# Mask constants over a loop's batches, self-attentions in two halves, and 18 unread matmuls before a top-k cross-attention's chunks

## The diff under test

- The GpSimd constants (three triangular masks, two sets of head selectors, an order matrix) are made in five pieces, one in each of the first layer's loop passes 1 to 5, between `scaled` and `shift`; before, all stood ahead of the loop.
- The self-attention of block 1 projects, scores, shifts, exponentiates, normalises, transposes and copies heads in two halves of 128x256, in other PSUM banks. Its unread matmuls between the value product and the last head product (3 and 1) are gone.
- The self-attentions of blocks 2 and 3 do the same from the scores on; their two reciprocals become one over both banks. In block 3 the `1 - y` moves from a VectorE operation into ScalarE's copy of the transposes.
- Before the first tile's chunks in the top-k cross-attention, 18 unread matmuls instead of 14.
- The router of the last layer counts and masks in six VectorE operations where there were nine to ten, and ScalarE's hand-placed table load ahead of the last self-attention is left out.

```diff
     def pool(e):                       # layer_l0_cross
         key_fold(0)
         scaled(0)
-        g.pool_masks(e)
         for b in range(B - 1):
             key_fold(b + 1)
             scaled(b + 1)
+            if b >= 1:
+                g.pool_masks(b - 1)    # 0..2: a triangular mask each, 3: heads, 4: orders, fold
             shift(b)

     def pe(e):                         # layer_l1_self
-        for n, (bank, w) in (("b_q", (0, wqT)), ("b_k", (1, wkT))):
-            for j in range(8): ...
-        (16 score matmuls)
-        for i in range(2):
-            t.matmul(g.ps[:, 2 + i, :], g.xnT, wvT[...])
-        fill(g, 3, 0)
-        pe_T(e, f["b_P"])
-        fill(g, 1, 0)
+        project(0)
+        project(1)
+        products(0)
+        products(1)
+        for i in range(2):
+            t.matmul(g.ps[:, i, :], g.xnT, wvT[...])
+        pe_T(e, f["b_P0"], 0)
+        pe_T(e, f["b_P1"], 1)
...
-        (16 matmuls of weights by values)
+        weighted(0)
+        weighted(1).then_inc(f["b_o"].sem, 1)
         fill(g, 1, 0)

     def dve(e):                        # layer_l1_self; each of these on 128x256
+        keys(0); keys(1)
+        shifted(0); shifted(1)
+        normed(0)
+        v.tensor_copy(V[:, 0:BANK], g.ps[:, 0, :])
+        normed(1)

     def act(e):                        # narrow_self, blocks 2 and 3
-            ln(a.activation(sm, sm, ACT.Tanh))
-            a.activation(sm, sm, ACT.Square)
-        a.activation(pT, g.ps[:, 6, :]..., ACT.Copy)
+        for half in range(2):
+            ...
+                ln(a.activation(part, part, ACT.Tanh))
+                a.activation(part, part, ACT.Square)
+        for half in range(2):
+            ...                        # block 2: Copy; block 3:
+                i = a.activation(dst, src, ACT.Identity, scale=-1.0, bias=1.0)
     def dve(e):
-            v.tensor_scalar(sm, sm, -1.0, 1.0, ALU.mult, ALU.add)

     def pe(e):                         # layer_l3_cross
         e.wait_ge(f["k_late0"].sem, f["k_late0"](1))
-        fill(g, 14, 2)
+        fill(g, 18, 2)

     def dve(e):                        # layer_l3_moe, the router
+        ln(v.tensor_tensor(level, vb, va, ALU.is_equal))
+        v.tensor_tensor(above, vb, va, ALU.is_gt)
+        ln(v.tensor_tensor(level, level, g.before, ALU.mult))
+        ln(v.tensor_reduce(se, beats, AX.X, ALU.add))
+        ln(v.scalar_tensor_tensor(out=ew, in0=se, scalar=2.0, in1=ew, op0=ALU.is_lt, op1=ALU.mult, accum_out=zs))

-                    if i > 3:
+                    if i > 3 and i != 11:
                         table(g)
```

More of the change, by code:

```diff
@@ L185, in pool, with pool_lower, pool_heads @@
         e.wait_ge(f["consts"].sem, f["consts"](1))
-    def pool_masks(e):
+    def pool_lower(dst, keep, fill):
         ln, p = g.link["pool"], nc.gpsimd
[L191 to L196, removed]
+        for half in range(2):
+            t = g.scratch if half else dst
+            ln(p.memset(t, keep))
+            ln(p.affine_select(out=t, in_=t, compare_op=ALU.is_ge, fill=fill, base=-S * half, pattern=[[-1, S]], channel_multiplier=1))
+        ln(p.tensor_copy(dst[64:128, :], g.scratch[64:128, :]))
+    def pool_heads():
+        ln, p = g.link["pool"], nc.gpsimd
         ln(p.memset(g.head_of, 1.0))
@@ L203, in pool_masks, with pool_orders @@
         ln(p.tensor_tensor(g.of4, g.of4, g.head_of[:, 12:16], ALU.add))
+    def pool_orders():
+        ln, p = g.link["pool"], nc.gpsimd
         ln(p.memset(g.before, 1.0))
@@ L208, in pool_masks @@
         ln(p.memset(g.cr_lo[:, :, DC:DC + 1], 0.0))
+    def pool_masks(i):
+        if i == 0:
+            pool_lower(g.causal, 0.0, NEG)
+        elif i == 1:
+            pool_lower(g.tri_mul, 1.0, 0.0)
+        elif i == 2:
+            pool_lower(g.tri_add, 0.0, -10000.0)
+        elif i == 3:
+            pool_heads()
+        elif i == 4:
+            pool_orders()
     def pool_late(e):
@@ L1693, in layer_l2_cross, with turned_weights, pe_T @@
     return cross_attention(g, 6, "l2x", "l2x_bo")
-def turned_weights(g, tmp, done, bank):
+def turned_weights(g, tmp, done, banks):
     sm = tmp.take(512).rearrange("p (j k) -> p j k", k=S)
     pT = tmp.take(512).rearrange("p (t n) -> p t n", n=P)
-    def pe_T(e, ready):
+    def pe_T(e, ready, half):
         e.wait_ge(ready.sem, ready(1))
-        for t in range(4):
-            i = g.nc.tensor.transpose(g.ps[:, bank, P * t:P * t + P], sm[:, 2 * t:2 * t + 2, :].rearrange("p j k -> p (j k)"), g.ident)
-        i.then_inc(done.sem, 1)
+        for t in range(2):
+            at = 4 * half + 2 * t
+            i = g.nc.tensor.transpose(g.ps[:, banks[half], P * t:P * t + P], sm[:, at:at + 2, :].rearrange("p j k -> p (j k)"), g.ident)
+        i.then_inc(done[half].sem, 1)
     return sm, pT, pe_T
@@ L1720, in layer_l1_self @@
     ln1 = own_layernorm(g, twice=True)
[L1721 to L1724, removed]
+    f = steps(g, flags(g, x_done=1), products="b_q0 b_k0 b_q1 b_k1 b_s0 b_s1 b_v0 b_v1 b_o b_y", rows_T="b_PT0 b_PT1",
+              dve_step="b_kT0 b_kT1 b_shift0 b_shift1 b_P0 b_v0_sb b_P1 b_oT", act_step="b_qT0 b_qT1 b_exp0 b_exp1 b_PT_sb0 b_v1_sb b_PT_sb1")
+    sm, pT, pe_T = turned_weights(g, tmp, [f["b_PT0"], f["b_PT1"]], (5, 7))
+    HALF = BANK // 2
+    cols = [slice(HALF * i, HALF * i + HALF) for i in range(2)]
+    scores = [g.ps[:, bank, 0:HALF].rearrange("p (j k) -> p j k", k=S) for bank in (4, 6)]
     def pe(e):
@@ L1742, in pe, with project @@
-        i.then_inc(f["b_s"].sem, 1)
-        for i in range(2):
-            t.matmul(g.ps[:, 2 + i, :], g.xnT, wvT[:, BANK * i:BANK * i + BANK], start=True, stop=True).then_inc(f["b_v%d" % i].sem, 1)
-        fill(g, 3, 0)
-        pe_T(e, f["b_P"])
-        fill(g, 1, 0)
-        e.wait_ge(f["b_PT_sb"].sem, f["b_PT_sb"](1))
+        def project(half):
+            for n, (bank, w) in (("b_q%d", (0, wqT)), ("b_k%d", (1, wkT))):
+                for j in range(4):
+                    jj = 4 * half + j
+                    i = t.matmul(g.ps[:, 2 * half + bank, S * j:S * j + S], w[:, P * jj:P * jj + P], g.xnT[:, 0:S], start=True, stop=True)
+                i.then_inc(f[n % half].sem, 1)
@@ new lines, in products, with weighted @@
+        def products(half):
+            e.wait_ge(f["b_qT%d" % half].sem, f["b_qT%d" % half](1))
+            e.wait_ge(f["b_kT%d" % half].sem, f["b_kT%d" % half](1))
+            for h in range(H // 2):
+                j, o = divmod(h, 2)
+                r, q = slice(DH * o, DH * o + DH), S * (4 * half + j)
+                i = t.matmul(scores[half][r, j, :], qT[r, q:q + S], kT[r, q:q + S], start=True, stop=True)
+            i.then_inc(f["b_s%d" % half].sem, 1)
+        def weighted(half):
+            e.wait_ge(f["b_PT_sb%d" % half].sem, f["b_PT_sb%d" % half](1))
+            for h in range(8 * half, 8 * half + 8):
+                j, o = divmod(h, 2)
+                tt, par = divmod(j, 2)
+                k = slice(S * par, S * par + S)
+                i = t.matmul(g.ps[DH * o:DH * o + DH, 2 + par, S * tt:S * tt + S], V[k, DH * h:DH * h + DH], pT[k, tt, S * o:S * o + S], start=True, stop=True)
+            return i
@@ L1750, in pe @@
+        project(0)
+        project(1)
+        products(0)
+        products(1)
+        for i in range(2):
+            t.matmul(g.ps[:, i, :], g.xnT, wvT[:, BANK * i:BANK * i + BANK], start=True, stop=True).then_inc(f["b_v%d" % i].sem, 1)
+        pe_T(e, f["b_P0"], 0)
+        pe_T(e, f["b_P1"], 1)
         e.wait_ge(f["b_v0_sb"].sem, f["b_v0_sb"](1))
         e.wait_ge(f["b_v1_sb"].sem, f["b_v1_sb"](1))
[L1752 to L1756, removed]
@@ L1757, in pe @@
-        i.then_inc(f["b_o"].sem, 1)
+        weighted(0)
+        weighted(1).then_inc(f["b_o"].sem, 1)
         fill(g, 1, 0)
@@ L1768, in act, with queries, exponentials, turned @@
         ln1["act"](e)
[L1769 to L1772, removed]
+        def queries(half):
+            e.wait_ge(f["b_q%d" % half].sem, f["b_q%d" % half](1))
+            a.activation(qT[:, cols[half]], g.ps[:, 2 * half, 0:HALF], ACT.Copy, scale=DH ** -0.5).then_inc(f["b_qT%d" % half].sem, 1)
+        def exponentials(half):
+            e.wait_ge(f["b_shift%d" % half].sem, f["b_shift%d" % half](1))
+            part = sm[:, 4 * half:4 * half + 4, :]
+            a.activation(part, part, ACT.Exp).then_inc(f["b_exp%d" % half].sem, 1)
+        def turned(half):
+            e.wait_ge(f["b_PT%d" % half].sem, f["b_PT%d" % half](1))
+            a.activation(pT[:, 2 * half:2 * half + 2, :], g.ps[:, (5, 7)[half], 0:HALF].rearrange("p (t n) -> p t n", n=P), ACT.Copy).then_inc(f["b_PT_sb%d" % half].sem, 1)
+        queries(0)
+        queries(1)
+        exponentials(0)
+        exponentials(1)
+        turned(0)
         e.wait_ge(f["b_v1"].sem, f["b_v1"](1))
-        a.activation(V[:, BANK:2 * BANK], g.ps[:, 3, :], ACT.Copy).then_inc(f["b_v1_sb"].sem, 1)
-        e.wait_ge(f["b_PT"].sem, f["b_PT"](1))
```

(97 more changed lines are left out.)

## The program it belongs to

```python
x = x + _L0_xattn_ref(ctx_768, _layernorm(x), mask, ...)     # all 8 batches are needed on every core
...
x = x + _L1_attn_ref(_layernorm(x), w_q, w_k, w_v, w_o)      # 16 heads of 64, causal softmax
x = x + _L1_ffn_ref(_layernorm(x), Wg, Wu, Wd)               # 8 experts, all taken
...
x = x + _L2_attn_ref(_layernorm(x), qkv_w, qkv_b, ...)       # 16 heads of 8, softmax
...
x = x + _L3_xattn_ref(_layernorm(x), ctx_768, ...)           # below
x = x + _L3_attn_ref(_layernorm(x), Wq, Wk, Wv, Wo, ...)     # 16 heads of 8, below
x = x + _L3_ffn_ref(_layernorm(x), W_router, ...)            # top 2 of 8 experts

# inside _L3_xattn_ref: 4 heads, the 32 best keys of each query
topv, topi = jax.lax.top_k(scores, 32)
attn = jnp.zeros_like(scores).at[bi, hi, ti, topi].set(jax.nn.softmax(topv, axis=-1))
attn_mean = attn.mean(axis=1)
# inside _L3_attn_ref
attn = 1.0 - jnp.tanh((pressure - phase_threshold) / tau) ** 2
attn = attn / (jnp.sum(attn, axis=-1, keepdims=True) + 1e-06)
```

## The kernel as it stood

| | before |
|---|---|
| time, median of 3 | 482.08 us (481.58 to 482.41) |
| the profiled execution's own time | 481.24 us |
| its span, slowest core (core 3) | 479.4 us (cores 472.8 to 479.4) |
| granted clock, mean of the span | 0.854 on core 3 (0.854 to 0.866) |
| busy: TensorE, VectorE, ScalarE, GpSimd | 79%, 63%, 41%, 46% |

### Its profile

How to read it: one execution, slowest core, us unless ns; L and a number is a source line. 1 busy time by engine, 2 the same in 40 slices (tenths; PEclk the granted TensorE clock), 3 DMA queues, 4 the chain that set the end, 5 groups by cost and what they waited for, 6 DMA issues and landing times.

```text
span 479.4 us, 7302 instructions; the slowest of 8 cores (472.8 to 479.4 us)
## 1 busy us (share of the span) xinstructions
PE 376.4 (79%) x2707; PEld 282.5 (59%) x2707; DVE 299.7 (63%) x738; ACT 197.3 (41%) x396; POOL 222.0 (46%) x247
## 2 busy tenths in 40 slices
PE   2887999999842538999978699999954738998367
PEld 1576999997721513678857365688833316774234
DVE  4897779888889667655441525655254499616354
ACT  3543355443239725365640333565613322113512
POOL 5988267775750021054439999444420198001000
PEclk9999599999967658999995999999975566599759
DMA  7629556000000000998000000000030000800000
GB/s 192 208 64 267 165 158 227 1 3 1 0 0 0 1 1 0 316 340 340 3 1 3 0 1 1 1 0 1 2 143 1 0 0 1 350 1 0 1 1 3
DMA packets 5796, 33.55 MB, mean 70 GB/s; under 512 B 1233, under 2 KB 2050, under 8 KB 4994
## 3 DMA queue, kind: packets, MB, share of 16 engines
q1 hardware_dynamic: 4992, 32.97, 20.9%
q10 hardware_dynamic: 770, 0.13, 0.2%
HBM read 32.96 MB, written 0.03 MB: 69 GB/s over the span
## 4 chain that ended last, share of the span: by engine, by line
PE 59%; DVE 20%; ACT 8%; issue 3%; DVEq 0%; ACTq 0%
PE banks L820 4%; PE banks L846 4%; PE banks L227 4%; PE banks L781 4%; PE banks L1592 2%; PE banks L1612 2%; PE banks L1608 2%; PE banks L1609 2%; PE banks L1593 2%; PE banks L1594 2%; PE banks L1571 2%; PE banks L1834 2%; DVE room L2516 2%; DVE room L2511 2%; ACT room L1070 2%
## 5 line engine op out<-in xcount | busy, mean ns | idle before, releaser
L1410 POOL TENSOR_TENSOR room<-room 128x768 bf16<-128x768 f32 (+1 forms) x24 | 40.6, 1693 | 70.8 <-ACT room L1449 42.5
L227 PE MATMUL banks<-ctx_hi 128*128 128x512 bf16 x171 | 51.7, 425 | 8.2 <-DVE room L2516 8.2
L1472 DVE TENSOR_REDUCE room<-banks 128x1 f32<-128x512 f32 x64 | 34.8, 585 | 22.6 <-PE banks L1571 22.1
L1448 ACT ACTIVATE room<-banks 128x768 bf16<-128x768 f32 (+1 forms) x32 | 27.7, 864 | 27.9 <-PE banks L1594 26.5
L488 POOL TENSOR_TENSOR room<-room 128x1792 f32<-128x1792 f32 x7 | 23.5, 3356 | 25.6 <-ACT room L677 25.6
L227 PEld LDWEIGHTS banks<-ctx_hi 128*128 128x128 bf16 x171 | 19.1, 119 | 25.6 <-issue 15.5
L781 PEld LDWEIGHTS banks<-room 97*128 97x128 f32 x208 | 27.3, 210 | 3.7 <-ACT room L663 3.0
L781 PE MATMUL banks<-room 97*128 97x128 f32 x208 | 28.3, 296 | 1.4 <-ACT room L663 1.3
L1592 PE MATMUL banks<-room,ctxT_hi 97*128 97x256 bf16 x104 | 28.5, 274 | 0.0
L1593 PE MATMUL banks<-room,ctxT_hi 96*128 96x256 bf16 x104 | 28.4, 273 | 0.0
L820 PE MATMUL banks<-room 98*128 98x128 f32 x208 | 27.7, 295 | 0.6 <-DVE room L548 0.6
(11 more groups left out here) (581 smaller groups left out, 968.8 us busy)
## 6 DMA issues: line engine op xcount, KB each, us to landing
room<-in_moe SPq DMA_DIRECT2D x1, 6144.0 KB, 29.4
room<-in_ctx_rows SPq DMA_DIRECT2D x9, 637.0 KB, 5.9
room<-in_ctx_T SPq DMA_DIRECT2D x8, 624.0 KB, 5.3
room<-in_moe SPq DMA_DIRECT2D x1, 4100.0 KB, 14.3
room<-in_l1s SPq DMA_DIRECT2D x1, 2048.0 KB, 11.5
room<-in_l1x SPq DMA_DIRECT2D x1, 1920.0 KB, 10.1
room<-in_l2x SPq DMA_DIRECT2D x1, 1920.0 KB, 33.6
room<-in_moe_b SPq DMA_DIRECT2D x1, 1024.0 KB, 6.3
```

What stands on the lines that cost most here:

```text
L227: g.nc.tensor.matmul(g.ps[:, bank, :], rows[:, 0:P], rows[:, 0:BANK], start=True, stop=True)
L1410: eng.tensor_tensor(pl[k % 3][:, 0:n, :], pf[k % 2][:, 0:n, :], ph[k % 3][:, 0:n, :], ALU.subtract).then_inc(sem, 1)
L1448: s.activation(ph[k % 3][:, 0:n, :], S_[k % 2][0:KP, 0:n, :], ACT.Exp).then_inc(f["x_ph"].sem, 1)
L1472: v.tensor_reduce(pm[:, u // 4, u % 4:u % 4 + 1], unit_bank(b, u)[:, 0:n], AX.X, ALU.max).then_inc(f["x_red"].sem, 1)
```

## Forecast, written ahead of the run

Latency chains were taken to set the time outside the dense loops, with TensorE's clock where the change acts. Terms 2.0 + 3.0 + 0.5 + 0.9 + 2.2 + 0.25 + 0.8 + 2.4 = 12.05 us gave 470.0 us, between 463.0 and 477.5.

## Measured

The edit saved 3.2% of the run time.

| | before | after |
|---|---|---|
| time, median | 482.25 us (4 runs) | 467.28 us (466.71 to 467.58, 4 runs) |
| ratio, 95% interval | | 0.9679 (0.9643 to 0.9715) |
| span of the slowest core (core 3 in both) | 479.4 us | 465.6 us |
| granted clock, mean over the span, core 3 | 0.854 | 0.883 |

A forecast was written before the change was run, and what follows sets the result against it.

The forecast's parts named there:

- Masks in the first loop: First loop: masks moved into GpSimd's idle time let the fold start 1.98 us earlier; TensorE idles about 1.2 us.
- the clock, counted at 3.0: First loop: TensorE's clock, 0.50 for 13 us after its idle time, may hold; at most 5 us, counted 3.
- the earlier fold, counted at 2.0: First loop: the fold, started at 35.0 instead of 36.98, gives back 1.98 us, nearly all on the path.
- The clock in the chunks: Top-k cross-attention: four more unread matmuls may hold the clock through 13 chunks; 6.8 us, chance 4 in 10, counted 2.4.
- Halves of the self-attentions: Self-attentions: overlapping halves save 0.5 us in block 1 (1.5 less clock loss), about 0.9 in block 2, 2.2 in block 3.
- the table load that stood ahead of the last of them: Ahead of the last self-attention: the table load counted for 0.25 us.
- The feared case: Neither clock holds; block 1's self-attention leaves TensorE at 0.50 into the experts: about 485 us; slower given 0.04.
- Router: Last layer's router: its change counted for 0.8 us.

## Afterwards

### Why the prediction was right, and which two of its steps were not

The forecast was 470.0 us, between 463.0 and 477.5; measured were 467.28 us, 15.0 us less than before.

**The main cause.** The kernel became faster because TensorE kept its full clock in two places where it had lost it after an idle stretch, and because the chains of dependent steps in the three self-attentions became shorter. The largest single part is the four more unread matmuls ahead of the top-k cross-attention's chunks: added to the spread masks they took the kernel from 0.9903 to 0.9775 of its former time, 6.2 us. In the kernel before, the chunks at half the clock ended so late that TensorE ran its 26 unread matmuls behind them until 422.12 us, 6.86 us after VectorE had made the second tile ready (415.26); with the clock held the two ended together. Fewer unread matmuls behind the chunks might give the same time; no run tried it. The mask constants alone took it to 0.9903 (0.9872 to 0.9933), 4.7 us. What is left, from 0.9775 to 0.9679, 4.6 us, came with the halves of the self-attentions, the router and the table load. Each of these differences is known to about 2.5 us, and they depend on the order: the halves, router and table load without the other two parts gave 6.1 us (0.9873, 0.9815 to 0.9930), perhaps because with the halves six of eight cores held the clock in the chunks on 14 matmuls in the traced execution.

**Masks in the first loop: right in mechanism and size.** I had said that the fold would start 1.98 us earlier, that TensorE's idle time would fall from 2.99 to about 1.2 us and that the clock, 0.50 for 13 us after it, might hold, 5 us together. The fold started 1.73 us earlier, TensorE's idle time became 1.25 us, the granted clock from 45 to 62 us went from 0.60 to 1.00, and core 3 ended the layer 5.0 us earlier; the masks alone were worth 4.7 us of the kernel. With the masks left in place and only the idle time filled by unread matmuls, the clock held there on all eight cores and the kernel was 2.4 us faster (0.9950, 0.9925 to 0.9974): the clock, counted at 3.0, is about half of the effect, and the other half is put down to the earlier fold, counted at 2.0.

**The clock in the chunks: the term that was mis-sized.** I had given the four matmuls a chance of 4 in 10 and counted 2.4 of 6.8 us (4 in 10 would be 2.7). They held the clock on all eight cores in both kernels that had them, and the layer went from 72.3 to 65.6 us, so the price was right and the chance too low. This term alone measured 4.3 us more than counted; that the total came out no further off, 15.0 us measured against 12.05 counted, is in part luck, since the router gave nothing of its 0.8 us and 1.1 us were given back where none was counted. I had read the idle gap before the chunks as the thing to close. Its length alone does not decide: with 14 matmuls cores kept the clock over gaps of 2.19 to 2.48 us and lost it over gaps of 1.04 us. What went with it was when the clock had risen under the unread matmuls, 2.35 to 3.23 us after the first of them on the 14 passes of the former kind, 3.48 to 5.20 us on 25 that all lost it (above 5.5 us, with gaps under 1 us, four passes kept it and three lost it). With 18 it held on 16 of 16 passes, for rises between 2.66 and 5.56 us. Four matmuls moved behind the gap did not help: 0.9796 of the former time, with 14 alone 0.9805. An early rise, more matmuls at the full clock and a longer gap come together, and four more matmuls ahead of the gap also shorten it; which of these the clock answers to, the runs do not separate. The Trainium skill, "TensorE: Matmul & The Clock Gate", Part 1, says that the window of the activity monitor that sets this clock is free-running and does not reset when a kernel starts, so that the point of transition varies. The traces agree that it varies: the clock rose 2.35 to 6.01 us after the first of the same 14 matmuls.

**The metric is the slowest of eight cores.** With 14 matmuls in the otherwise changed kernel six of eight cores already kept the clock and ended the layer in 65.6 us, yet the kernel took 471.0 us (468.4 to 474.2), since one core that loses it sets the time. That spread went with 18: 466.7 to 467.6. In the execution of 474.2 us core 1 had a span of 472.4 us at a mean clock of 0.855, and six of the other seven had spans under 466 us at 0.878 or more. A look at one core's trace could not have told this.

**Halves of the self-attentions: right.** Counted were 0.5, 0.9 and 2.2 us, and 0.25 for the table load that stood ahead of the last of them; core 3 gained 0.5, 0.7 and 2.2, the table load included. That the halves also make it likelier that 14 matmuls hold the clock in the chunks (18 of 24 core passes, without them 1 of 24) stood in no term. In block 1 the halves are worth 2.1 us on cores 0, 2, 5, 6 and 7 and only about 0.5 on 1, 3 and 4. On core 3 the granted clock, 1.00 at 261, was 0.50 from 265 to 267, and the last product took 3.60 us instead of 1.97. The unread matmuls that this part dropped may be why; that was not tried by itself. The feared case, a clock of 0.50 into the experts, did not come: that layer took 17.9 us, as before.

**Router: wrong.** I had counted 0.8 us for fewer VectorE operations in it. VectorE's chain did become 0.6 us shorter, 2.74 to 2.16, but it was not what ended last, neither before nor after: TensorE's matmuls of the first four experts, at a granted clock of 0.50, ended at 465.80 before, 0.63 us after the router's weights, and end at 451.9 now, 1.4 us after them, and the transpose of the weights stands behind them. The layer took 18.1 us, before 17.9. I had read the length of a chain without looking at what the in-order engine ahead of its consumer was doing.

**What was not foreseen.** In the first loop core 3 now waits 2.19 us for a batch of context rows to land, where it did not wait before; six of the other cores waited 0.58 to 0.95 us after, and all seven 0.25 to 2.93 us before. Core 3 also gave back 0.5 us between the first layer's end and that of block 1's cross-attention, and 0.6 us in block 2's; no run looked for the reason. Of the second the traces show the place: the VectorE operation that ends the layer norm ahead of block 2's cross-attention took 1.12 to 1.15 us on cores 1, 3 and 4, and 0.34 us on the other five, before 0.46 to 0.54 us on all eight. On core 3 a GpSimd operation ran through nearly all of it; whether that is the cause was not tested.

### What to carry to other kernels

Where TensorE goes from a long idle stretch into a latency-bound stage, look at the granted clock of every core, not of one: unread matmuls ahead of the stage are worth what the stage's slowdown costs only if they hold the clock on all of them, and here they had to stand before the wait, not behind it. Unread matmuls queued behind a slow stage are on the path themselves: 26 of them held up the second tile here. GpSimd work that nobody needs soon belongs into its idle time later in a loop; here 7 us of constants ahead of a loop cost 4.7 us, about half of it through TensorE's clock. Before counting a shorter chain, see that its consumer is not behind longer work on an in-order engine.

### What the runs showed of the hardware

In the kernel before TensorE was busy all through the 13 chunks, with an unread 128x512 bf16 matmul behind each, and on core 3 its granted clock stayed at 0.50 from 400.7 us to the chunks' end, 14 us; on all eight cores it rose only under the 27 unread matmuls in a row behind them, 1.2 to 3.0 us after the first. Once risen, the clock stayed at 1.00 through the second tile's chunks, which have no unread matmuls at all (L2375 and L2379, 422 to 426 us in the kernel before). A TensorE that the profile counts as busy is therefore not yet one at its full clock. And the clock that had just risen under 14 matmuls was lost in 29 of 48 core passes a few microseconds later, over gaps as short as 0.92 us.
